# Project of a step on its own table of units in a fused attention and feed-forward kernel

**Trace summary.** How to read it: one execution, slowest core, us unless ns; L and a number is a source line. 1 busy time by engine, 2 the same in 40 slices (tenths; PEclk the granted TensorE clock), 3 DMA queues, 4 the chain that set the end, 5 groups by cost and what they waited for, 6 DMA issues and landing times.

```text
span 419.2 us, 7420 instructions
## 1 busy us (share of the span) xinstructions
PE 391.6 (93%) x2770; PEld 172.1 (41%) x2770; DVE 292.4 (70%) x720; ACT 304.1 (73%) x378; POOL 98.7 (24%) x136
## 2 busy tenths in 40 slices
PE   7999979879999999999999999999999999999983
PEld 6565532113323344443323444432334444367452
DVE  4978779995356667668666676696576766986764
ACT  2436579979997988888879788888888888812440
POOL 3034000000000044343100443441004333400870
PEclk9899999989999999999999999999999999999995
DMA  8934964000000202020300000002000000010001
GB/s 252 355 122 139 278 149 132 0 20 9 12 20 0 59 0 59 2 57 2 108 0 21 1 20 2 19 2 70 0 2 0 3 0 2 2 50 2 1 2 53
DMA packets 17799, 21.23 MB, mean 51 GB/s; under 512 B 2016, under 2 KB 15072, under 8 KB 17760
## 3 DMA queue, kind: packets, MB, share of 16 engines
q1 hardware_dynamic: 16480, 18.62, 14.7%
q0 software_dynamic: 480, 1.57, 1.1%
q10 hardware_dynamic: 800, 0.53, 0.4%
HBM read 13.90 MB, written 6.82 MB: 49 GB/s over the span
## 4 chain that ended last, share of the span: by engine, by line
PE 63%; DVE 21%; ACT 9%; issue 4%; POOL 1%; DMA 1%; DVEq 0%; POOLq 0%; ACTq 0%
PE pv L915 19%; PE scores L902 10%; PE ffn L955 10%; ACT probs L714 8%; PE ffn L969 5%; PE scores L826 4%; PE ffn L846 2%; PE pv L826 2%; PE scores L1100 2%; DVE w_pos L1409 2%; DVE w_pos L1412 2%; PE misc L932 1%; PE ffn L932 1%; DMA x_sb<-_attn_hidden_states_dram 1%; DVE pv_squares L1470 1%
## 5 line engine op out<-in xcount | busy, mean ns | idle before, releaser
L714 ACT ACTIVATE probs<-scores 128x1024 f32<-128x1024 f32 x235 | 229.0, 1031 | 35.4 <-PE scores L902 35.0
L915 PE MATMUL pv<-probs,v_all 128*32 128x512 f32 x1024 | 137.5, 609 | 3.4 <-DVE pv_squares L1470 3.3
L902 PE MATMUL scores<-q_wide_op,k_wide_op 48*128 48x512 f16 x470 | 82.0, 385 | 6.9 <-ACT probs L714 4.6
L902 PEld LDWEIGHTS scores<-q_wide_op,k_wide_op 48*128 48x128 f16 x470 | 19.7, 93 | 93.6 <-ACT probs L714 61.8
L1511 DVE SCALAR_TENSOR_TENSOR w_neg<-w_pos,ffn 128x256 f32<-128x256 f32 x48 | 20.2, 421 | 45.8 <-ACT w_pos L718 45.6
L955 PE MATMUL ffn<-w_stage,w_gu_t 128*128 128x256 f16 x384 | 50.2, 274 | 2.0 <-DVE w_pos L1514 0.9
L955 PEld LDWEIGHTS ffn<-w_stage,w_gu_t 128*128 128x128 bf16 x384 | 33.7, 97 | 38.7 <-issue 33.6
L618 POOL TENSOR_TENSOR w_neg<-w_pos 128x256 f32<-128x256 f32 x42 | 27.4, 653 | 86.3 <-DVE w_pos L1514 86.3
L615 POOL TENSOR_TENSOR w_neg<-w_pos 128x256 f32<-128x256 f32 x6 | 4.0, 668 | 161.7 <-DVE w_pos L1514 110.0
L915 PEld LDWEIGHTS pv<-probs,v_all 128*32 128x32 f32 x1024 | 20.3, 108 | 42.5 <-issue 34.1
L1236 DVE TENSOR_TENSOR w_neg<-w_pos,w_neg 128x256 f16<-128x256 f32 x48 | 34.4, 716 | 1.6
(11 more groups left out here) (218 smaller groups left out, 454.0 us busy)
## 6 DMA issues: line engine op xcount, KB each, us to landing
q_wide_op<-q_scratch SPq DMA_DIRECT2D x32, 96.0 KB, 2.3
k_wide_op<-k_scratch SPq DMA_DIRECT2D x16, 192.0 KB, 3.5
x_sb<-_attn_hidden_states_dram SPq DMA_DIRECT2D x4, 512.0 KB, 8.4
w_stage<-in_L_ffn_w_gate_up_dram SPq DMA_DIRECT2D x2, 1024.0 KB, 13.5
q_scratch<-probs SPq DMA_DIRECT2D x8, 256.0 KB, 2.7
out_dram<-w_stage POOLq DMA_DIRECT2D x6, 256.0 KB, 2.5
w_bf<-in_L_wmod_dram SPq DMA_DIRECT2D x1, 1024.0 KB, 9.1
q_scratch<-probs SPq DMA_DIRECT2D x8, 128.0 KB, 3.0
```

Of the source, the lines that this page charges most:

```text
L714: nc.scalar.activation(probs[:, u % RING, p], scores_bank(i, u, p)[:], ACT.Exp).then_inc(probs_made, 1)
L902: ins = mm(scores_bank(i, u, p)[:, e, :], k_op[rows, 2 * g + p, kt * P:(kt + 1) * P], q_op[rows, i % 2, 2 * g + p, :], start=True, stop=True)
L915: ins = mm(pv_ps[32 * h:32 * h + 32, :], v_all[:, i // 2, g, kt, h // 2, :], probs[:, u % RING, h // 2, h % 2, :], start=(kt == 0), stop=( ...
```

**Starting point.**

| what | value |
|---|---|
| time, median of 3 runs | 421.09 us (419.52 to 423.05) |
| the profiled execution's own time | 420.99 us |
| its span | 419.2 us |
| TensorE matmuls, busy | 391.6 us, 93% |
| ScalarE, busy | 304.1 us, 73% |
| VectorE, busy | 292.4 us, 70% |
| GpSimd, busy | 98.7 us, 24% |
| chain that ended last, shares | TensorE 63%, VectorE 21%, ScalarE 9%, issue 4% |
| an exponential (line 714), mean | 1031 ns, 235 of this form |
| a tanh of a step (line 718), mean | 476 ns, 48 |

**Task.**

```python
h = _layernorm(x) * (1 + ca) + sa
x = x + ga * attention(h)                      # softmax(q k^T / 4) v, then wo
h = _layernorm(x) * (1 + cb) + sb
gate, up = split(h @ ternary(w_gate_up).T)     # 2 x 1024 columns
u = silu(gate) * up
x = x + gb * (u * rsqrt(mean(u * u) + eps)) @ ternary(w_proj).T
```

**Modification.** Sixteen `gate_up` and sixteen `project` calls a turn stay, in the same order among themselves, on two tables. A step's project now stands one unit behind its gate-up. Before, 15 units held a gate-up and a project (the project being that of the step before), unit 10 a gate-up alone and unit 30 a project alone. After, units 11, 12, 15, 16, 19, 22, 23, 24, 27, 28 and 29 hold both, 10, 14, 18, 21 and 26 a gate-up alone, 13, 17, 20, 25 and 30 a project alone. From step 3 on each gate-up stands in a later unit than before. The row sums of half 1 go from unit 30 to unit 31.

```diff
-        AT_FFN = (10, 11, 12, 13, 14, 15, 16, 18, 19, 21, 22, 23, 24, 26, 27, 28)
+        AT_FFN = (10, 11, 12, 14, 15, 16, 18, 19, 21, 22, 23, 24, 26, 27, 28, 29)
+        AT_PROJECT = (11, 12, 13, 15, 16, 17, 19, 20, 22, 23, 24, 25, 27, 28, 29, 30)
         AT_NEW_QUAD = (10, 18, 26)
-        AT_TOGETHER = (3, 8, 11, 12, 13, 14, 15, 16, 19, 22, 23, 24, 27, 28)
+        AT_TOGETHER = (3, 8, 11, 12, 15, 16, 19, 22, 23, 24, 27, 28, 29)
         AT_LEAVE = 20
-        AT_RMS = (22, 30)
+        AT_RMS = (22, 31)
         AT_FINISH = (26, 27, 28)
-        AT_LAST_PJ = 30
...
                         s = AT_FFN.index(u)
                         gate_up(i, s)
                         scores(i, u, 1, wide)
-                        if s:
-                            project(i, s - 1)
                         weigh(i, u - LAG)
                         continue
...
                     if ffn and u in AT_FFN:
-                        s = AT_FFN.index(u)
-                        gate_up(i, s)
-                        project(i, s - 1)
+                        gate_up(i, AT_FFN.index(u))
+                    if ffn and u in AT_PROJECT:
+                        project(i, AT_PROJECT.index(u))
...
-                        if u == AT_LAST_PJ:
-                            project(i, STEPS - 1)
                         if u in AT_RMS:
                             sum_squares(i, AT_RMS.index(u))
...
-                        if u == AT_RMS[1]:
+                        if u == AT_PROJECT[-1]:
                             leave_pj(i, 1)
```

**After the run.** Change in run time: +4.5%.

| | before | after |
|---|---|---|
| time, median of 6 runs | 421.05 us | 440.5 us |
| ratio, 95% interval | | 1.045 (1.0417 to 1.0482) |
| the profiled execution's own time | 420.99 us | 437.92 us |
| its span | 419.2 us | 436.2 us |

The account below looks back on a forecast made before the run. TensorE was taken to set the pace in units 10 to 30. Waits of 2.5 us a turn less 0.4 to 1.4 us idle gave 3 to 6 us in three turns, plus 0.5 us at the end: 426 us, range 420 to 431.

Parts of the forecast that it names:

- project alone comes before its data: Units 13, 17, 20, 25 and 30: project without a gate-up arrives about 0.5 us too early, 2.5 us a turn.
- less the idle time of 0.4 to 1.4 us: TensorE's own idle time, nearly all at the turn's end, was subtracted from 2.5 us, leaving 1.1 to 2.1 us a turn.
- the work on TensorE stays the same, it only moves between units: Units 10 to 30: TensorE's work unchanged, so evening out wins back at most its idle time, 0.4 to 1.4 us a turn.
- The end of the last turn: Last step and row sums one unit later, VectorE's closing chain starts about 1 to 2 us later; 0.5 us added.
- The rival: Four fewer units holding both save 0.41 us each, 4.9 us in all, giving 416 us; faster by over 1% 0.10.

**Why the prediction was only half right.**

The forecast was 426 us with a range of 420 to 431 us, slower; it became slower, 440.5 us. The direction and the wait it was built on were right. The balance was not: 5 us of loss were forecast and 19.4 us measured. Of the turns alone 1.1 to 2.1 us each were forecast, and 5.9 us each (17.7 us in three) show in the trace: 3.1 us are project's waits, 1.1 us gate-up's and 1.6 us a longer busy time of TensorE.

**Right: project alone comes before its data.** The claim was that a project with no gate-up in front reaches TensorE about 0.5 us before VectorE's split is done. In the trace after, four of the five in a turn wait 0.41 to 0.54 us and the fifth 1.06 us, 9.3 us in all, where 7.5 us were forecast. This is the main cause of the slowdown: with only these waits taken away (the five projects multiply a tile that is long ready) the time is 430.3 us, 10.2 of the 19.4 us; with three of the five put back behind a gate-up it is 432.5 us, 8.0 us back. And it is enough by itself: two projects moved alone into empty units of the kernel before cost 4.0 us.

TensorE takes its matmuls in program order, so a blocked project holds up work that is ready: in unit 13 of after the scores and the gate-up of unit 14 stood behind it, and the products that this gate-up waits for had ended 1.1 us earlier (241.42 us against the project's start at 242.56 us). The Trainium skill, "PSUM — Partial Sum Buffer", section "Engine vs sequencer instructions", says the same of the queue: matmuls start and complete in program order. The trace agrees, with this 1.1 us.

**A step that failed: "less the idle time of 0.4 to 1.4 us".** The forecast took the waits (2.5 us a turn) and subtracted TensorE's idle time at the turn's end, which left 1.1 to 2.1 us a turn. The second turn, from the first product with wo to that of the next turn, takes 88.8 us instead of 82.7 us: +6.1 us. Nothing was absorbed: TensorE's idle time in it goes from 2.15 to 6.60 us, more than the 3.1 us of project's waits. TensorE's wait for exponentials is 4.8 us where it was 4.6 us; that idle time lies at the turn's end and in the next turn's first units, and a wait in the middle of the turn does not use it up.

**A step that failed: "the work on TensorE stays the same, it only moves between units".** The matmuls are the same, but TensorE is busy with them for 1.6 us more in each turn, at a granted clock of 1.00 before and after. The records of matmuls that follow one another overlap: one of scores is 385 ns long, four in a row take 0.61 us, two pairs apart 2 x 0.39 us. On the chain a project behind a gate-up adds 0.44 us, one behind a wait 0.61 us. The new table has more such breaks. This is 4.9 us in three turns, at which the forecast put nothing.

**What the forecast left out.** It reckoned with one loop, gate-up to split to project, and not with the shorter one, gate-up to tanh to the two products to the next gate-up. A gate-up after a unit without a project comes too early as well: 2.68 us from one to the next where the work is 2.51 us. Gate-up's idle time went from 2.0 to 5.4 us. A part of that, and the fifth project's longer wait, comes from the end of the turn: four steps instead of three now meet the stages that finish the first half of the block on VectorE, which then works without a pause for 12.4 us (281.40 to 293.81 us). With these stages moved elsewhere the waits for VectorE fall by 2.6 us in the trace, the three turns by 3.4 us and the median by 2.4 us, though the two intervals of the medians still touch.

**The end of the last turn** was put at +0.5 us. The wait there is 1.94 us against 0.67 us, +1.27 us in the trace; the row sums moved alone do the same to the trace and give 421.7 us, ratio 1.0001 (0.9973 to 1.0030). The term is small either way.

The account of the trace, before to after: in the three turns 17.7 us, of it project's idle time 9.4 us, gate-up's 3.4 us and TensorE's busy time 4.9 us; at the end of the last turn 1.3 us. These 19.0 us are close to the 19.4 us of the medians. The two spans differ by 17.0 us only, since the last stage, which has the same matmuls in both kernels, is 1.8 us shorter in the trace of after (granted clock 0.95 instead of 0.88) and the part ahead of the turns 0.2 us.

**The rival, out.** The strongest way to the other side was that units with 2.95 us of TensorE against 2.54 us of ScalarE would each win 0.41 us when relieved. Two such units relieved, all else as before, made the kernel 4.0 us slower, and with the new table and no wait for the split it is still 9.3 us slower than before. TensorE was busy for 37.00 of 37 us across full and empty units before, so the sum over several units was what counted, and that did not get smaller.

**Open.** With the waits for the split gone 9.3 us are left. In that trace the three turns are 7.4 us longer than before, 3.5 us of it idle (gate-up's waits) and 3.9 us busy, and the end of the last turn adds 1.3 us. No run takes the gate-up's waits or the busy time away alone, so these two parts are read from the trace and not shown by a change. Moving only the last step to unit 29 costs 4.4 us, but partly in another way (TensorE waits for ScalarE behind the emptied unit 28, +2.8 us), so it can't simply be added in.

**What to carry to other kernels.**

On an engine that works in order and has no idle time, a table of units is a list of distances: ask how much other work stands between a producer's start and its consumer, and hold that against the length of the loop through the other engines. Here a full unit had 2.95 us; from a gate-up's end to the end of its split it takes 2.56 us, from one gate-up to the next at the least 2.68 us, and units cut short below that showed the loop as a wait. Evening out work between units paid nothing here, where the trace shows TensorE without idle time across full and light units. Subtract idle time from a new wait only if both lie in the same place, and do not take busy time as fixed when a row of matmuls is broken up.

**What the runs showed beyond that.**

A project alone can wait to the hundredth of a microsecond alike in different kernels: 0.54 us in units 13, 17 and 25 of after and in units 17 and 25 of the kernel with two projects moved. In unit 30 it is 1.06 us in after, 0.60 us with only the last step moved and 0.54 us with the finish stages elsewhere, so a wait read in one trace can be carried over only together with what stands ahead of it. Its price was higher than the wait: two projects moved alone made the three turns 5.7 us longer, about 0.95 us for each of the six, of which the wait is 0.54 us and TensorE's longer busy time 0.32 us.
